# Pacing the loads of one partial sum, and an earlier start for one split of a context block, in a decoder layer with a mixture of experts

## The diff under test

The loads of `yodd` alternate between two semaphores, and from the third on each waits for the one two before it; who reads a tile waits on the semaphore of its load. And the low part of context block 1 waits for the last scale of the recurrence, `rstE`, where it waited for the landing of the last scatter.

```diff
             for n in range(NT // OT):
+                if n >= 2:
+                    sp.wait_ge(yo_l[n % 2], 16 * (n // 2))
                 sp.dma_start(yodd[:, n * OT:(n + 1) * OT, :],
-                             y_d[1][...].rearrange("(n p) d -> p n d", p=P)).then_inc(yo_l[n * OT // PT], 16)
+                             y_d[1][...].rearrange("(n p) d -> p n d", p=P)).then_inc(yo_l[n % 2], 16)
...
             for t in range(PT):
-                pe.wait_ge(yo_l[t // PT], 16 * (PT // OT))
+                pe.wait_ge(yo_l[t // OT % 2], 16 * (t // OT // 2 + 1))
                 nc.tensor.matmul(PB[t][:, :], ident, yodd[:, t, :], start=True, stop=False)
...
             for t in range(PT, NT, 2):
                 pe.wait_ge(yn3_made, t - PT + 1)
-                pe.wait_ge(yo_l[t // PT], 16 * (PT // OT))
+                pe.wait_ge(yo_l[t // OT % 2], 16 * (t // OT // 2 + 1))
...
                     if not front and m == 3:
-
-                        dve.wait_ge(scat1[KD - 1], 16 * B)
+                        dve.wait_ge(rstE_made, 4 * B)
                         low(1, ctx_hi, 2, ctx_lo)
...
             for n in range(2):
-                dve.wait_ge(yo_l[n], 16 * (PT // OT))
+                dve.wait_ge(yo_l[n], 16 * (NT // OT // 2))
```

More of the change, by code:

```diff
@@ L567, in _ @@
             for n in range(NT // OT):
+                if n >= 2:
+                    sp.wait_ge(yo_l[n % 2], 16 * (n // 2))
                 sp.dma_start(yodd[:, n * OT:(n + 1) * OT, :],
-                             y_d[1][n * OT * P:(n + 1) * OT * P, :].rearrange("(n p) d -> p n d", p=P)).then_inc(yo_l[n * OT // PT], 16)
+                             y_d[1][n * OT * P:(n + 1) * OT * P, :].rearrange("(n p) d -> p n d", p=P)).then_inc(yo_l[n % 2], 16)
             sp.wait_ge(added[0], before_add(NP - 1, 1)[1] + 16)
```

## What the kernel has to compute

```python
x = _layernorm(x + attn(x, Wq, Wv, Wg, Wo, beta, ln_g, ln_b))       # linear recurrence over 512 steps, 4 sequences
x = _layernorm(x + xattn(x, token_ids, ctx, ctx, ctx))              # each token goes to one of 4 context blocks
x = _layernorm(x + moe(x, gate_w, wg, wu, wd))                      # 64 experts, top 8, capacity 128
# moe, its end: every chosen expert's row, weighted, is added to its token
g = out_pad[eid, slot] * (w.reshape(-1) * valid)[:, None]
y = jnp.zeros((T, Hd)).at[tok].add(g)                               # T = 2048 tokens, Hd = 512
```

## Where the time went without the edit

| what | value |
|---|---|
| median of 3 runs | 771.89 us (767.49 to 772.49) |
| the profiled execution | 772.49 us, span 770.6 us |
| PE, DVE, ACT, POOL busy | 86%, 61%, 44%, 57% |
| chain that ended last, by engine | PE 37%, DMA 36%, issue 10%, POOL 7%, DVE 6% |
| DMA to landing of the last additions but one, in the chain (712.81 to 724.90 us) | 5.32, 5.12, 5.08 us |
| loads of `y_d[1]` (L568), issue to landing | 4.6 to 11.6 us, median 7.7 |
| DMA moved in the last 45 us | 13.5 MB, mean 300 GB/s |
| first weight loads of L868, start to start | 0.85 us; from the seventh on 0.43 us |

### One profiled run, no edit

The page is one execution under the profiler, slowest core; times in us unless marked ns, Lnnn a source line. Parts: engine busy times, 40 slices in busy tenths (PEclk is TensorE's granted clock), DMA queues, the critical chain, the costliest instruction groups (busy, mean ns, idle before and its releaser), DMA issues.

```text
span 770.6 us, 10893 instructions
## 1 busy us (share of the span) xinstructions
PE 661.3 (86%) x3232; PEld 511.8 (66%) x3233; DVE 470.8 (61%) x1118; ACT 337.5 (44%) x492; POOL 436.5 (57%) x483
## 2 busy tenths in 40 slices
PE   4999989999857999999941999989998999899465
PEld 3778778777635888888830777766666666677222
DVE  4554445464644566565644888778777787876016
ACT  4133223242532333333330477656666666667106
POOL 2010421224450477676773478888888888888505
PEclk9999999999988999999965899999999999999879
DMA  9960120402329364344694899999999999997797
GB/s 360 366 263 1 73 92 1 165 0 82 154 94 327 110 237 132 127 143 139 233 289 158 269 308 343 342 340 345 341 339 337 342 338 345 339 341 136 92 372 300
DMA packets 80130, 175.63 MB, mean 228 GB/s; under 512 B 7624, under 2 KB 8142, under 8 KB 78544
## 3 DMA queue, kind: packets, MB, share of 16 engines
q1 hardware_dynamic: 60816, 125.78, 46.1%
q0 software_dynamic: 19264, 49.24, 23.8%
HBM read 130.54 MB, written 46.17 MB: 229 GB/s over the span
## 4 chain that ended last, share of the span: by engine, by line
PE 37%; DMA 36%; issue 10%; POOL 7%; DVE 6%; ACT 3%; SPq 1%; POOLq 1%; DVEq 0%; ACTq 0%
DMA y_d<-obuf,idx 29%; PE pb L731 13%; PE pb L606 11%; PE pb L641 3%; DMA raw<-wffn_h 2%; PE pb L753 2%; DMA par<-par_h 1%; PE pb L868 1%; POOL y_d L1569 1%; PE pb L720 1%; POOL rstC L1444 1%; PE pb L747 1%; DMA raw<-y_d 1%; PE pb L871 1%; POOL xs_d L1457 1%
## 5 line engine op out<-in xcount | busy, mean ns | idle before, releaser
L606 PE MATMUL pb<-parts 128*128 128x512 f32 x576 | 141.0, 402 | 13.8 <-ACT parts L1310 10.2
L606 PEld LDWEIGHTS pb<-parts 128*128 128x128 f32 x576 | 109.9, 193 | 37.6 <-ACT parts L1310 9.9
L1569 POOL DMA_INDIRECT y_d<-obuf,idx x64 | 105.0, 1641 | 31.0 <-issue 18.9
L731 PE MATMUL pb<-parts,z_hi 128*128 x456 | 110.5, 398 | 3.5 <-issue 2.0
L731 PEld LDWEIGHTS pb<-parts,z_hi 128*128 128x128 f32 x456 | 85.4, 190 | 22.6 <-issue 5.7
L1400 ACT ACTIVATE obuf<-pb,wgt 128x512 f32<-128x512 f32 x64 | 43.4, 688 | 103.0 <-DMA y_d<-obuf,idx 67.7
L1542 POOL DMA_INDIRECT yTf<-x_d,idx x32 | 46.4, 1449 | 31.0 <-issue 19.9
L844 PE MATMUL pb<-raw,hT 128*128 128x512 f32 x108 | 53.4, 617 | 1.3 <-ACT hT L1387 1.3
L1542 POOL DMA_INDIRECT z_rawf<-x_d,idx x32 | 46.0, 1438 | 11.4 <-issue 9.2
L887 DVE TENSOR_TENSOR parts<-raw,parts 128x2048 fp32r<-128x2048 f32 (+1 forms) x12 | 27.3, 2285 | 33.6 <-ACT parts L1310 26.2
L1375 ACT ACTIVATE x_r<-pb 128x512 fp32r<-128x512 f32 x64 | 35.7, 612 | 26.9 <-PE pb L806 25.9
(11 more groups left out here) (186 smaller groups left out, 1399.0 us busy)
## 6 DMA issues: line engine op xcount, KB each, us to landing
raw<-wffn_h SPq DMA_DIRECT2D x54, 768.0 KB, 16.9
raw<-wffn_h SPq DMA_DIRECT2D x27, 512.0 KB, 17.8
raw<-blocks_h SPq DMA_DIRECT2D x8, 1024.0 KB, 6.5
wrest<-wffn_h SPq DMA_DIRECT2D x32, 256.0 KB, 14.8
raw<-y_d SPq DMA_DIRECT2D x16, 512.0 KB, 5.9
gateT<-wffn_h SPq DMA_DIRECT2D x10, 768.0 KB, 18.6
xs_d<-z_rawf SPq DMA_DIRECT2D x1, 4902.0 KB, 29.3
ubuf<-xs_d SPq DMA_DIRECT2D x19, 258.0 KB, 2.8
```

The lines of the kernel that those rows point to most:

```text
L606: last = nc.tensor.matmul(bank[:, :], w[wp][:, k, m * P:(m + 1) * P], parts[:, bass.ds((b % 2) * BLOCK + xp + k * S, S)], start=(n + k == ...
L731: last = nc.tensor.matmul(bank[:, :], rows[xp][:, k * P:(k + 1) * P], parts[:, bass.ds(e * BLOCK + wp + k * D, D)], start=(n + k == 0), st ...
L1569: O.indirect_dma_start(y_d[y], bass.IndirectOffsetOnAxis(idx4[:, u, s:s + 1], 0), obuf[:, u % 2, s, :], None, bounds_check=T + P - 1, oob_ ...
```

## Measured

Run time went up by 1.0%.

| | before | after |
|---|---|---|
| median of the runs | 770.07 us (4 runs, 767.49 to 772.49) | 778.85 us (4 runs, 772.74 to 781.33) |
| ratio, 95% interval | | 1.0104 (1.0075 to 1.0135): 8.0 us, 5.8 to 10.4, on 770.07 |
| the profiled execution, its span | 772.49 us, 770.6 us | 774.62 us, 772.7 us |
| PE, DVE, ACT, POOL busy | 86%, 61%, 44%, 57% | 86%, 61%, 44%, 57% |

The kernel became 1% slower. The busy shares are the same, so the time is waiting. All 37 recorded runs of the changed kernel have a median of 778.19 us, close to that of the four. The two profiled executions lie only 2 us apart, since the one of before is at the slow end of its runs and the one of after near the fast end; they are read for their mechanisms, from one event to the next, and the sizes are taken from timed runs.

The account below looks back on a forecast made before the run. It took waits in two places to decide: scatters held at the recurrence's end, +1.5, and the tail's loads, 0 give or take 2. 771.9 + 1.5 + 0 = 773.4, set to 772.8 for the spread of earlier runs; range 768.5 to 777.

Parts of the forecast that it names:

- the size of the paced chain: Tail, odd loads: 3.5 us per load alone; two in flight start the fourth pair near 741 to 742, even loads about unchanged.
- this idle time: Tail: PE can begin its first matmuls before 738.81, yet stands idle until the even sums land near 747.
- PE's clock: Tail, after PE's idling: passes may again be 0.85 us apart instead of 0.43; DVE follows as before, within the tail's 0.
- What the pacing gains: Tail: the last addition, 6.7 us after its issue against 5.1, may land 1.6 earlier, but the pacing eats that.
- The held scatter: End of the recurrence: moved DVE operation holds POOL's last two scatters; the last starts about 1.8 us later, counted +1.5.

## Afterwards

### Why the prediction was wrong: the paced loads took longer than was counted

The main cause of the measured 8.0 us (5.8 to 10.4) is the pacing of the loads of the odd partial sum (`y_d[1]`) with two in flight. Alone it cost 8.1 us (ratio 1.0106, 1.0076 to 1.0136); with four in flight, and nothing else changed, it cost 0.8 us (ratio 1.0010, 0.9983 to 1.0038). Counted from the first odd load to the end, the trace of the changed kernel is 6.2 us longer than that of the kernel before (46.8 and 40.6 us). The prediction was 772.8 us, no change that matters; 778.85 us was measured.

- **The step that failed: the size of the paced chain.** The prediction took one load of 512 KB alone as 3.5 us and let the fourth pair of odd loads start at 741 to 742, 11 to 12 us after the first, so that the loads of the even sum (`y_d[0]`) would start about where they did. The 3.5 us were an estimate below every landing that it had read (4.6 us and more). In the changed kernel that pair started 15.8 us after the first load (725.90 to 741.73), as three loads in series took 6.36, 4.96 and 4.03 us; with the pacing alone it was 16.4 us. Beside each other and beside the last additions, a load took a median of 4.9 us, not 3.5. In the first 16 us from the first odd load DMA moved a mean of 234 GB/s in the changed kernel and 231 with the pacing alone, against 297 with four in flight and 294 and 330 in two traces with all eight at once. The pair did start at 741.73, inside the forecast of 741 to 742, and the even loads at 742.15 instead of 742.42, but that is luck: in this execution the odd loads began at 725.90 and not at 730.00, so the agreement hides a delay of 4 us. The even loads stand behind the odd ones in the same queue and waited 3.2 us after the last addition had landed, 5.1 us with the pacing alone. By the Trainium skill, "DMA: Bandwidth & Descriptors", section "Anatomy of one DMA — SWDGE (gpsimd) path", a DMA takes about 2.0 us fixed and then its bytes at 436 GB/s; the estimate for 512 KB from it is 3.2 us, and though it is stated for another way of issuing, the shortest landing seen here, 3.5 us, is near it, and the loads in series are well above.
- **The path to the end changed.** In the kernel before, the last wait did not go through the even loads: PE ran the odd tiles from 738.81 and the even ones from 748.05 without a gap. In the changed kernel it does: PE began the odd tiles 4.3 us after the first odd load instead of 8.8, and gained nothing by it, as it then stood idle for 8.47 us until the first even load had landed, at 748.1. The prediction saw this idle time coming, but let the late end of the paced chain and the idle time cost nothing.
- **A term named but counted as zero: PE's clock.** The prediction saw that PE would idle before the even tiles and that its passes might be 0.85 us apart, and then wrote that DVE follows as before. In the changed kernel the granted clock was 0.50, the lower of its two levels (1.2 GHz), when the even matmuls began, after 8.47 us without work; from them to the end took 24.5 us instead of 22.55. Nine needless matmuls in that gap kept the clock at 1.00 and brought those 24.5 us back to 22.7. It is worth 1.8 to 2.0 us in the traces; in timed runs the kernel with them was 1.3 us under the changed one, and the two intervals overlap, so that the timed gain is not clear of zero.
- **What the pacing gains is small and was not the problem.** The last addition landed 6.6 us after the start of its issue in the changed kernel and 7.7 with the pacing alone, against 8.3 in the kernel before and 9.0 and 7.8 in the two other traces without pacing. The prediction set 6.7 against 5.1 us here, but the 5.1 us of its forerunners counts from the start of the issue and the 6.7 from its end; from the same start it is 8.3 against 5.1, so there was more to gain than the 1.6 us that it allowed. The wait behind the paced loads was longer than the gain.
- **The held scatter was right, in mechanism and within the noise in size.** Forecast: a DVE subtraction of 2.29 us started beside the scatters holds POOL and moves the next stage by about 1.5 to 1.8 us. With that part alone the third scatter took 2.71 us instead of 1.05 and the time was 1.0027 of before (0.9996 to 1.0058), 2.1 us; with the subtraction done twice 1.0036 (1.0014 to 1.0059), 2.8 us. The two traces of one and two subtractions show 1.4 and 3.1 us more between the last scale and the first transposes, and in the changed kernel it is 1.7. The timed size of one subtraction is not clear of zero; the hold of the scatter, 1.66 or 1.67 us, is the same in those three traces. By the Trainium skill, "SBUF — State Buffer", section "Who interferes with whom", a DVE instruction with two SBUF inputs contends with a GpSimd instruction that reads SBUF; the trace agrees: the scatter began 0.5 us after the subtraction did and ended 0.93 us after it. The same section infers that such a subtraction does not stall the making of a DMA's descriptors; here it held an indirect DMA's preparation by 1.66 us, and the measurement decides.

The parts, 8.1 and 2.1 us, add up to 10.2, within the interval of the 8.0 of the whole. In the traces of before and after, the stretch from the last scale to the transposes grew by 1.7 us and that from the first odd load to the end by 6.2, together 7.9 us. This agreement is closer than single traces allow, as the tail without pacing took 40.6 us in one and 42.1 in another. With four in flight it took 44.5 us, 2.4 to 3.9 more than without pacing, where the timed runs say 0.8 (up to 2.9): whether a part of the loss is left there stays open.

Moving the even loads to ScalarE's queue, so that they start as soon as the addition has landed, gained nothing (ratio 1.0127, 1.0059 to 1.0195): the odd loads then came so late that DVE waited for them with its first statistics, until 755.35. So it is the rate of the transfers with two in flight that costs, and the order in the queue is how it reaches the end in the changed kernel.

### What to carry to other kernels

Before pacing a run of loads, multiply the landing time that the trace shows for such a load, among its neighbours, by the length of the chain, and compare it with the event that the loads behind it in the queue wait for; if the chain is longer, it has become the critical path. Raise the number in flight until it is shorter: here, with four, the last odd load went out before the last addition had landed, and with two it did not. Count both from an event that the change cannot move, and not by the clock of the execution. And an operation that is moved to an earlier place to fill idle time of one engine has to be checked against what the neighbour on a shared resource does there.

### What the runs showed of the hardware that was not expected

- In the second to the fourth 4 us from the first odd load, two loads of 512 KB in flight moved 221 to 253 GB/s with the pacing alone and 231 to 305 in the changed kernel, and four 311 to 370 GB/s. All eight at once moved 320 to 400 GB/s in the kernel before, the last of these stretches with even loads in it. Each figure holds the last additions too.
- After a stretch at a granted clock of 1.00 and 3.32 us without matmuls, PE's next matmuls ran at 0.50 through the whole following stretch of 4 us.
- An indirect DMA of POOL that began beside a DVE subtraction of two SBUF tiles took 2.71 or 2.72 us instead of 1.05, ending 0.93 us after the subtraction; a second subtraction right behind the first did not hold it on (2.72 us).
